# Layer norm apply split between VectorE and ScalarE in a fused FFN, attention, FFN kernel

## The chip, the cores and the metric

The kernel runs on the 8 cores of one Trainium2 chip. Each core computes one of the 8 sequences by itself (1024 tokens of 256 features); the cores exchange nothing. The metric is the device time in microseconds of the slowest of the 8 cores.

## What is computed

```python
x = x + 0.5 * ffn(layernorm(x), w_gate, w_up, w_down)
x = x + attention(layernorm(x), qkv_w, qkv_b, out_w, out_b)
x = x + 0.5 * ffn(layernorm(x), w_gate, w_up, w_down)

def layernorm(x):          # no gain, no bias
    return (x - mean(x)) / sqrt(var(x) + 1e-5)
def ffn(x, wg, wu, wd):    # hidden size 768
    return (silu(x @ wg.T) * (x @ wu.T)) @ wd.T
def attention(x):          # causal linear attention, 16 heads of 16
    q1, k1 = elu(q) + 1, elu(k) + 1
    return (q1 . cumsum(k1 v)) / (q1 . cumsum(k1) + 1e-6) @ out_w + out_b
```

## The kernel before

A core works on two halves of 512 tokens, and a half is four token tiles of 128 rows (one token per partition, 256 features along the free axis). There are six layer norms, numbered `at` = 1 to 6: halves 0 and 1 of the first FFN (1, 2), of the attention (3, 4) and of the second FFN (5, 6). Each is a chain over the engines:

- VectorE (`ln_stats`): four BN_STATS (L558), then six operations on 128x4 columns, up to `var_eps` (L573).
- GpSimd (`pow_rstd`, L326): `rstd` = `var_eps` to the power of -0.5.
- VectorE (`ln_apply`, L582): four TENSOR_SCALAR, (x - mean) * rstd, each into one token tile of `xn`. The semaphore `xn_ready` rises after tile 1 and after tile 3.
- TensorE (`transpose_xn`, L929): four transposes of tiles 0 and 1, then four of tiles 2 and 3, each group behind its own count of `xn_ready`.
- ScalarE (`copy_xt`, L426) copies the transposes out of PSUM as the high float16 part, and VectorE (`lo_of_xt`, L593) makes the low part. Projections and FFN products read both.

A step of the FFN is one of 24 blocks of 128 hidden features for one half: TensorE makes gate and up (L915), ScalarE the silu (L435), VectorE `h` = silu * up (L604), ScalarE the high float16 part of `h` (L440), GpSimd the low part (L351), and TensorE adds the block into the down product (L982). `gate(steps)` on ScalarE issues for each step the silu and then the copy L440, which waits until VectorE has made that step's `h`.

The order on every engine is written out by hand, in one function `program` per engine, and an engine executes strictly in this order. On TensorE `transpose_xn` of norm 2 stands between the up product of step 3 and the down product of step 1; that of norm 3 between the down product of step 6 and the gate product of step 9; that of norm 6 between the down products of steps 15 and 16. On ScalarE `copy_xt` of the same norms stands behind `gate` of step 3, 8 and 17. On VectorE `ln_apply` of norm 2 stands ahead of a reduction over a weight (`largest(0, ...)`, L725), two bias columns and `h` of step 3; that of norm 3 ahead of `h` of step 8; that of norm 6 ahead of `h` of step 17.

`keep_clock` issues products of zeros to keep TensorE active. GpSimd and VectorE operate at the same time on several stretches, so some rows of `xn` are long.

Of the kernel before, what the change touches and what calls it, by code (L numbers as in the profile page):

```python
# [1 line left out]

# [6 lines left out]
ALU = mybir.AluOpType  # L24
ACT = mybir.ActivationFunctionType
# [3 lines left out]
P = 128  # L29
# [4 lines left out]
T = HALF // P  # L34
# [36 lines left out]
N_LN = 6  # L71
# [8 lines left out]
def build(nc, x, w_gate, w_up, w_down, w_qkv, b_cols, b_v, w_out, b_out, out):  # L80
# [3 lines left out]
    with ExitStack() as ctx:  # L84
        def sb(name, shape, dt=FP32):
            return ctx.enter_context(nc.sbuf_tensor(name, shape, dt))

        def sem(name):
            return ctx.enter_context(nc.semaphore(name))
# [48 lines left out]
        xin = sb("xin", [P, 2, T, E])  # L138
        xr = sb("xr", [P, 2, T, E])
        xb = sb("xb", [P, 2, T, E])  # L140
        xn = sb("xn", [P, T, E])
# [6 lines left out]
        mean = sb("mean", [P, T])  # L148
        var_eps = sb("var_eps", [P, T])
        rstd = sb("rstd", [P, T])  # L150
        silu = sb("silu", [P, 2, HALF])
        hT = sb("hT", [P, 2, KF, HALF])
        h32 = sb("h32", [P, 2, HALF])
# [42 lines left out]
        mean_done = sem("mean_done")  # L196
        var_ready = sem("var_ready")
        rstd_ready = sem("rstd_ready")
        xn_ready = sem("xn_ready")
        xt_done = sem("xt_done")  # L200
        xt_copied = sem("xt_copied")
        xt_lo_done = sem("xt_lo_done")
# [205 lines left out]
        def _(act):  # L408
# [5 lines left out]
            def hi_of_attention_weights():  # L414
                for w, w16, loaded in ((wqkv, wqkv16, att_w_loaded[0]), (wo, wo16, att_w_loaded[1])):

                    act.wait_ge(loaded, 16)
                    nc.scalar.activation(w16[:, :, 0, :], w[:, :, :], ACT.Copy, scale=W_UP).then_inc(att_hi_done, 1)

            def copy_xt(split, h, at):  # L420
                for i in range(2):
                    tok = slice(i * PAIR, i * PAIR + PAIR)
                    dst = xT16[:, h, :, 0, tok] if split else xT[:, h, :, tok]

                    act.wait_ge(xt_done, 2 * (at - 1) + i + 1)
                    nc.scalar.activation(dst, ps[:, XT_BANK[(at - 1) % N_LN] + i, :].rearrange("p (k n) -> p k n", k=KE),  # L426
                                         ACT.Copy).then_inc(xt_copied, 1)

            def gate(split, b, steps):
                for n in steps:  # L430
                    s = n % NS
                    act.wait_ge(gate_done, b * N_GU + (n + 1))

                    act.wait_ge(h_done, b * N_GU + (n - 1 + 2))
                    nc.scalar.activation(silu[:, n % 2, :], ps[:, GATE, :], ACT.Silu,  # L435
                                         scale=W_SCALE / XN_UP).then_inc(silu_done, 1)
                    if split:

                        act.wait_ge(h_done, b * N_GU + (n + 1 + 2))
                        nc.scalar.activation(hT16[:, s // KF, s % KF, 0, :], h32[:, n % 2, :],  # L440
                                             ACT.Copy).then_inc(h_hi_done, 1)

            def elu_parts(split, b, h):

                c_att = 1.0 / (XN_UP * (W_UP if split else 1.0))
                for j in range(4):
                    src = ps[:, PROJ_BANK[j], :]
                    act.wait_ge(proj_done, b * N_PROJ + (4 * h + j + 1))

                    act.wait_ge(kq_done, b * N_PROJ + (4 * h + j - 1 + 2))  # L450
                    if j % 2 == 0:
                        nc.scalar.activation(elu_m[:, 0, :], src, ACT.Relu, bias=minus_bqk[:, j:j + 1],
                                             scale=-c_att).then_inc(relu_done, 1)
                    else:

                        act.wait_ge(min_done, b * 4 + (2 * h + j // 2 + 1))
                    nc.scalar.activation(elu_r[:, j % 2, :], src, ACT.Relu, bias=bqk[:, j:j + 1], scale=c_att)
                    if j % 2 == 0:

                        act.wait_ge(relu_done, b * 4 + (2 * h + j // 2 + 1))  # L460
                    nc.scalar.activation(elu_e[:, j % 2, :], elu_m[:, j % 2, :], ACT.Exp,  # L461
                                         scale=c_att if j % 2 else -1.0).then_inc(elu_done, 1)
                for f in range(KE):

                    act.wait_ge(kq_done, b * N_PROJ + (4 * h + f + 1 + 2))
                    nc.scalar.activation(qz[:, f, 0, :], qT[:, f, :], ACT.Copy,
                                         scale=parity[:, 0:1]).then_inc(qz_done, 1)

            def copy_k(b, h):
                for i in range(2):  # L470

                    act.wait_ge(kt_done, b * N_VP + (2 * h + i + 1))
                    nc.scalar.activation(k_tok[:, 2 * i:2 * i + 2, :],
                                         ps[:, V_BANK[h] + i, :].rearrange("p (t e) -> p t e", t=2),
                                         ACT.Copy).then_inc(ktok_done, 1)

            def copy_den(b, h):
                for f in range(KE):

                    act.wait_ge(den_done, b * 4 + (2 * h + f + 1))  # L480
                    nc.scalar.activation(den[:, f, :], ps[:, GATE + f, :], ACT.Identity,
                                         bias=den_eps[:, 0:1]).then_inc(den_copied, 1)

            def hi_of_o(split, b, n):
                if split:
                    tok = slice(n % T * P, n % T * P + P)

                    act.wait_ge(o_done, b * N_CH + (n + 1))
                    nc.scalar.activation(oT16[:, :, 0, tok], o32[:, :, tok], ACT.Copy).then_inc(o_hi_done, 1)  # L489

            def load_table(func):

                nc.scalar.activation(spare_act[:, 0:1], zero[:, 0:1], func)

            def program(split, b):
                ln = b * N_LN
                copy_xt(split, 0, ln + 1)
                gate(split, b, (0, 1, 2))
                if split:
                    hi_of_attention_weights()  # L500
                gate(split, b, (3,))
                copy_xt(split, 1, ln + 2)
                gate(split, b, range(4, 9))
                copy_xt(split, 0, ln + 3)
                gate(split, b, (9, 10))
                load_table(ACT.Exp)
                elu_parts(split, b, 0)
                load_table(ACT.Silu)
                copy_k(b, 0)
                gate(split, b, (11,))  # L510
                copy_den(b, 0)
                load_table(ACT.Exp)
                for n in range(T):
                    hi_of_o(split, b, n)
                copy_xt(split, 1, ln + 4)
                elu_parts(split, b, 1)
                load_table(ACT.Silu)
                copy_k(b, 1)
                copy_den(b, 1)
                copy_xt(split, 0, ln + 5)  # L520
                hi_of_o(split, b, 4)
                gate(split, b, (12,))
                hi_of_o(split, b, 5)
                gate(split, b, (13,))
                hi_of_o(split, b, 6)
                hi_of_o(split, b, 7)
                gate(split, b, (14, 15, 16, 17))
                copy_xt(split, 1, ln + 6)
                gate(split, b, range(18, 2 * NS))

# [14 lines left out]
        def _(dve):  # L545
# [29 lines left out]

            def ln_apply(src, at):
                dve.wait_ge(rstd_ready, at)
                if at > 1:

                    dve.wait_ge(xt_done, 2 * (at - 1))  # L580
                for t in range(T):
                    last = nc.vector.tensor_scalar(xn[:, t, :], src[:, t, :], mean[:, t:t + 1],  # L582
                                                   rstd[:, t:t + 1], ALU.subtract, ALU.mult)
                    if t % 2:
                        last.then_inc(xn_ready, 1)

            def lo_of_xt(split, h, at):
                if split:
# [320 lines left out]
        def _(pe):  # L909
# [12 lines left out]

            def transpose_xn(at):
                for i in range(2):
                    pe.wait_ge(xn_ready, 2 * (at - 1) + i + 1)
                    for f in range(KE):
                        for t in (2 * i, 2 * i + 1):
                            col = f * PAIR + (t % 2) * P
                            last = nc.tensor.transpose(ps[:, XT_BANK[(at - 1) % N_LN] + i, col:col + P],  # L929
                                                       xn[:, t, f * P:f * P + P], ident[:, :])  # L930
                    last.then_inc(xt_done, 1)
# [383 lines left out]
```

## Time and profile before

| | us |
|---|---|
| three runs, slowest core | 189.31, 191.28, 192.99 |
| median | 191.28 |
| profiled execution, span of the slowest core (core 3) | 191.6 |
| the spans of all cores in it | 179.0 to 191.6 |
| TensorE busy in the span (matmul) | 157.5 |
| VectorE busy | 118.8 |
| ScalarE busy | 67.1 |
| GpSimd busy | 58.1 |

The page gives busy time by engine, then a picture of the span in 40 slices of 4.8 us (tenths of busy time; the row PEclk is TensorE's granted clock in tenths), and the chain of work that ended last. The timeline gives rows as: start us, duration us, engine, line, operation, out<-in with shapes, count, and in brackets how long the engine had been idle before and what released it. A row with a count merges neighbouring instructions of one line.

### The profile page before, as it was taken

To read this page: it belongs to the slowest core of one execution; us is meant where nothing else is said; L and a number is where in the kernel's file an instruction comes from. 1 tells how busy PE (TensorE), PEld (TensorE's weight loads), DVE (VectorE), ACT (ScalarE), POOL (GpSimd) and SP (SyncE) were. 2 spreads that over 40 slices of the span, in tenths; PEclk is the share of its full clock that TensorE was granted. 3 is DMA by queue.
4 is the path that set the end of the run, shared out by engine and by line. 5 is a ranking of instruction groups with operands and counts; after the bars stand their busy time and mean duration, and the time that the engine had idled before them with its cause. 6 is when DMAs were issued, how large, how long until landed. Compare 5 with 4: busy or idle time off the path is not lost.

```text
span 191.6 us, 4388 instructions; the slowest of 8 cores (179.0 to 191.6 us)
## 1 busy us (share of the span) xinstructions
PE 157.5 (82%) x1897; PEld 90.2 (47%) x1897; DVE 118.8 (62%) x242; ACT 67.1 (35%) x113; POOL 58.1 (30%) x64
## 2 busy tenths in 40 slices
PE   7300699699789999899799997999999999999800
PEld 2100434446243655577474653655567556355500
DVE  2303748985872496569974799944572588783230
ACT  3030234364347695500024952312123233444200
POOL 2007105335444229411312267003033060244000
PEclk9955579889999999999999888655788888888855
DMA  5998100000000000000000000000000000300003
GB/s 133 269 286 242 56 0 2 3 0 0 0 0 3 2 0 3 0 3 7 5 0 3 0 2 3 3 0 3 3 3 3 0 0 0 109 0 3 0 28 94
DMA packets 4504, 6.11 MB, mean 32 GB/s; under 512 B 384, under 2 KB 3712, under 8 KB 4480
## 3 DMA queue, kind: packets, MB, share of 16 engines
q1 hardware_dynamic: 4480, 5.77, 10.3%
q8 instruction: 17, 0.28, 0.6%
q14 instruction: 7, 0.06, 0.1%
HBM read 4.72 MB, written 1.05 MB: 30 GB/s over the span
## 4 chain that ended last, share of the span: by engine, by line
PE 45%; DVE 25%; issue 15%; ACT 8%; POOL 4%; POOLq 0%; DVEq 0%; ACTq 0%
PE ps L915 22%; PE ps L982 6%; DVE xn L582 6%; PE ps L1095 4%; PE ps L1047 3%; PE ps L929 3%; DVE stats L558 3%; PE ps L1069 2%; DVE scores L664 2%; DVE h L604 2%; DVE xr L623 2%; DVE kcum L657 2%; ACT elu_e L461 2%; DVE rden L683 2%; PE ps L1077 2%
## 5 line engine op out<-in xcount | busy, mean ns | idle before, releaser
L351 POOL TENSOR_TENSOR hT<-h,hT 128x512 f16<-128x512 f32 x22 | 26.2, 1194 | 54.8 <-ACT hT L440 54.8
L915 PE MATMUL ps<-xT,wg 128*128 128x512 f16 x96 | 30.1, 444 | 0.6 <-ACT silu L435 0.3
L915 PE MATMUL ps<-xT,wu 128*128 128x512 f16 x96 | 28.1, 420 | 1.3 <-DVE h L604 1.3
L440 ACT ACTIVATE hT<-h 128x512 f16<-128x512 f32 x24 | 15.1, 630 | 38.6 <-DVE h L604 38.6
L982 PE MATMUL ps<-wd,hT 128*128 128x256 f16 x192 | 27.7, 295 | 0.3 <-DVE hT L616 0.2
L604 DVE SCALAR_TENSOR_TENSOR h<-ps,silu 128x512 f32<-128x512 f32 x24 | 16.5, 689 | 16.6 <-ACT silu L435 8.6
L982 PEld LDWEIGHTS ps<-wd,hT 128*128 128x128 f16 x192 | 19.6, 105 | 8.0 <-issue 2.7
L929 PE MATMUL ps<-ident,xn 128*128 128x128 f32 x48 | 8.5, 318 | 17.4 <-DVE xn L582 17.2
L435 ACT ACTIVATE silu<-ps 128x512 f32<-128x512 f32 x24 | 14.2, 590 | 15.7 <-PE ps L915 15.6
L915 PEld LDWEIGHTS ps<-xT,wu 128*128 128x128 f16 x96 | 9.3, 106 | 16.3 <-issue 7.6
L915 PEld LDWEIGHTS ps<-xT,wg 128*128 128x128 f16 x96 | 9.6, 107 | 13.4 <-issue 6.3
L929 PEld LDWEIGHTS ps<-ident,xn 128*128 128x128 f32 x48 | 6.0, 158 | 20.1 <-POOL v_tok L373 14.5
L683 DVE RECIPROCAL rden<-den 128x256 f32<-128x256 f32 x8 | 13.9, 1742 | 0.0
L582 DVE TENSOR_SCALAR xn<-xin,mean,rstd 128x256 f32<-128x256 f32 x8 | 6.3, 852 | 11.8 <-POOL rstd L326 11.8
L1047 PE MATMUL ps<-qz,kT 32*64 32x128 f32 x256 | 12.5, 318 | 0.1
L921 PE MATMUL ps<-zeros 128*128 128x512 f16 x33 | 11.4, 497 | 1.4 <-POOL zeros L304 1.4
L1095 PE MATMUL ps<-scores,v_tok 64*32 64x64 f32 x512 | 12.0, 239 | 0.5 <-DVE scores L664 0.4
L489 ACT ACTIVATE oT<-o 128x256 f16<-128x256 f32 x8 | 3.3, 417 | 24.7 <-DVE o L691 24.7
L359 POOL TENSOR_TENSOR oT<-o,oT 128x256 f16<-128x256 f32 x8 | 5.4, 671 | 20.9 <-ACT oT L489 20.9
L426 ACT ACTIVATE xT<-ps 128x512 f16<-128x512 f32 x12 | 6.6, 588 | 13.8 <-PE ps L929 13.8
L915 PE MATMUL ps<-xT,wqkv 128*128 128x512 f16 x48 | 10.9, 384 | 0.4 <-ACT silu L435 0.2
L593 DVE TENSOR_TENSOR xT<-ps,xT 128x512 f16<-128x512 f32 x12 | 7.7, 679 | 4.2 <-ACT xT L426 4.2
(96 smaller groups left out, 220.8 us busy)
## 6 DMA issues: line engine op xcount, KB each, us to landing
xin<-x SPq DMA_DIRECT2D x4, 256.0 KB, 8.3
out<-xr SPq DMA_DIRECT2D x4, 256.0 KB, 2.5
wg<-w_gate SPq DMA_DIRECT2D x1, 768.0 KB, 8.1
wu<-w_up SPq DMA_DIRECT2D x1, 768.0 KB, 10.5
wd<-w_down SPq DMA_DIRECT2D x1, 768.0 KB, 13.0
wqkv<-w_qkv SPq DMA_DIRECT2D x1, 768.0 KB, 11.5
wo<-w_out SPq DMA_DIRECT2D x1, 256.0 KB, 11.4
bv<-b_v SPq DMA_DIRECT2D x1, 128.0 KB, 7.0
```

The source lines that it names most:

```text
L351: nc.gpsimd.tensor_tensor(hT16[:, s // KF, s % KF, 1, :], h32[:, n % 2, :], hT16[:, s // KF, s % KF, 0, :], ALU.subtract).then_inc(h_lo_do ...
L435: nc.scalar.activation(silu[:, n % 2, :], ps[:, GATE, :], ACT.Silu, scale=W_SCALE / XN_UP).then_inc(silu_done, 1)
L440: nc.scalar.activation(hT16[:, s // KF, s % KF, 0, :], h32[:, n % 2, :], ACT.Copy).then_inc(h_hi_done, 1)
L582: last = nc.vector.tensor_scalar(xn[:, t, :], src[:, t, :], mean[:, t:t + 1], rstd[:, t:t + 1], ALU.subtract, ALU.mult)
L604: nc.vector.scalar_tensor_tensor(out=h32[:, n % 2, :] if split else hT[:, s // KF, s % KF, :], in0=ps[:, UP, :], scalar=W_SCALE * (H_UP if ...
L683: nc.vector.reciprocal(rden[:, :, tok], den[:, :, tok]).then_inc(rden_ready, 1)
L915: last = nc.tensor.matmul(dst, stationary, moving, start=(i == 0), stop=(i == len(terms) - 1))
L921: nc.tensor.matmul(ps[:, bank, :], zeros16[:, 0:P], zeros16[:, :], start=True, stop=True)
L929: last = nc.tensor.transpose(ps[:, XT_BANK[(at - 1) % N_LN] + i, col:col + P], xn[:, t, f * P:f * P + P], ident[:, :])
L982: last = nc.tensor.matmul(dst, part, (wd16 if split else wd)[:, k, :], start=(k == 0 and r == 0 and t % 2 == 0), stop=(k == KF - 1), skip_ ...
L1047: last = nc.tensor.matmul(ps[a * SUB:a * SUB + SUB, SC + g % 2, col:col + P], kT[rows, f, at:at + SUB], qz[rows, f, :, at:at + SUB], start ...
L1095: last = nc.tensor.matmul(ps[GROUP * g:GROUP * g + GROUP, NUM, col:col + SUB], v_padded(keys, c, 8 * f + 2 * g + v), scores[keys, n % 2, g ...
```

## The change

Tiles 0 and 1 of each norm are applied by VectorE as before. Tiles 2 and 3 are applied by ScalarE, as Identity(rstd * x + shift) with `shift` = -mean * rstd, a 128x4 column that VectorE makes with one more SCALAR_TENSOR_TENSOR ahead of its own two tiles. Two semaphores, `xn_front` (VectorE) and `xn_back` (ScalarE), take the place of `xn_ready`; TensorE's transposes keep their place and their order and wait for the one and then for the other.

```diff
+            def ln_apply_back(at):
+                src = (xin[:, 0], xin[:, 1], xr[:, 0], xr[:, 1], xr[:, 0], xr[:, 1])[(at - 1) % N_LN]
+
+                act.wait_ge(shift_ready, at)
+                if at > 1:
+
+                    act.wait_ge(xt_done, 2 * (at - 1))
+                for t in (2, 3):
+                    last = nc.scalar.activation(xn[:, t, :], src[:, t, :], ACT.Identity, bias=shift[:, t:t + 1],
+                                                scale=rstd[:, t:t + 1])
+                last.then_inc(xn_back, 1)
...
             def program(split, b):
                 ln = b * N_LN
+                ln_apply_back(ln + 1)
                 copy_xt(split, 0, ln + 1)
                 gate(split, b, (0, 1, 2))
                 if split:
                     hi_of_attention_weights()
                 gate(split, b, (3,))
+                ln_apply_back(ln + 2)
                 copy_xt(split, 1, ln + 2)
                 gate(split, b, range(4, 9))
+                ln_apply_back(ln + 3)
                 copy_xt(split, 0, ln + 3)
                 gate(split, b, (9, 10))
...
-                for n in range(T):
+                for n in range(T - 1):
                     hi_of_o(split, b, n)
+                ln_apply_back(ln + 4)
+                hi_of_o(split, b, T - 1)
                 copy_xt(split, 1, ln + 4)
...
+                ln_apply_back(ln + 5)
                 copy_xt(split, 0, ln + 5)
...
                 gate(split, b, (14, 15, 16, 17))
+                ln_apply_back(ln + 6)
                 copy_xt(split, 1, ln + 6)
...
             def ln_apply(src, at):
                 dve.wait_ge(rstd_ready, at)
+                nc.vector.scalar_tensor_tensor(out=shift[:, :], in0=mean[:, :], scalar=-1.0, in1=rstd[:, :],
+                                               op0=ALU.mult, op1=ALU.mult).then_inc(shift_ready, 1)
                 if at > 1:
 
                     dve.wait_ge(xt_done, 2 * (at - 1))
-                for t in range(T):
+                for t in range(2):
                     last = nc.vector.tensor_scalar(xn[:, t, :], src[:, t, :], mean[:, t:t + 1],
                                                    rstd[:, t:t + 1], ALU.subtract, ALU.mult)
-                    if t % 2:
-                        last.then_inc(xn_ready, 1)
+                last.then_inc(xn_front, 1)
...
             def transpose_xn(at):
                 for i in range(2):
-                    pe.wait_ge(xn_ready, 2 * (at - 1) + i + 1)
+                    pe.wait_ge((xn_front, xn_back)[i], at)
```

ScalarE's order around norm 2, as the difference of its rows (`silu` is L435 and `hT` the copy L440 of one step; the last such pair ahead of the new row is step 3, the one behind it is step 4):

```order
-L418 ACTIVATE wqkv<-wqkv 128x2x768
-L418 ACTIVATE wo<-wo 128x2x256
+L406 ACTIVATE wqkv<-wqkv 128x2x768
+L406 ACTIVATE wo<-wo 128x2x256
 L435 ACTIVATE silu<-ps 128x512
 L440 ACTIVATE hT<-h 128x512
+L416 ACTIVATE xn<-xin,shift,rstd 128x256 x2
 L426 ACTIVATE xT<-ps 128x2x256 x2
 L435 ACTIVATE silu<-ps 128x512
```

The two new activations stand behind the copy of step 3's `h` (the rows of L418 and L406 are the same statements under another line number). Around norm 3, where the pair ahead of the new row is step 8 (norm 6 reads the same, behind step 17):

```order
 L435 ACTIVATE silu<-ps 128x512
 L440 ACTIVATE hT<-h 128x512
+L416 ACTIVATE xn<-xr,shift,rstd 128x256 x2
 L426 ACTIVATE xT<-ps 128x2x256 x2
 L435 ACTIVATE silu<-ps 128x512
```

Here too they stand behind the copy of `h` and ahead of the copies of the transposes. VectorE around norm 2 and the `h` of step 3, before:

```order
35 L604 SCALAR_TENSOR_TENSOR h<-ps,silu 128x512
36 L582 TENSOR_SCALAR xn<-xin,mean,rstd 128x256 x4
37 L725 TENSOR_REDUCE absmax<-wg 128x1
38 L720 TENSOR_SCALAR minus_bqk<-bqk 128x4
39 L721 TENSOR_SCALAR bqk_up<-bqk 128x4
40 L604 SCALAR_TENSOR_TENSOR h<-ps,silu 128x512
```

and the same place of the changed kernel:

```order
36 L612 SCALAR_TENSOR_TENSOR h<-ps,silu 128x512
37 L585 SCALAR_TENSOR_TENSOR shift<-mean,rstd 128x4
38 L591 TENSOR_SCALAR xn<-xin,mean,rstd 128x256 x2
39 L733 TENSOR_REDUCE absmax<-wg 128x1
40 L728 TENSOR_SCALAR minus_bqk<-bqk 128x4
41 L729 TENSOR_SCALAR bqk_up<-bqk 128x4
42 L612 SCALAR_TENSOR_TENSOR h<-ps,silu 128x512
```

Between `rstd` and the next `h` VectorE now has one small product and two tiles, where it had four tiles; the reduction and the bias columns keep their place.

## Rows read from the trace of the kernel before

**Rows 1.** The page: busy time, TensorE's granted clock by slice, chain by engine.
```profile
PE 157.5 (82%) x1897; PEld 90.2 (47%) x1897; DVE 118.8 (62%) x242; ACT 67.1 (35%) x113; POOL 58.1 (30%) x64
...
PEclk9955579889999999999999888655788888888855
...
PE 45%; DVE 25%; issue 15%; ACT 8%; POOL 4%; POOLq 0%; DVEq 0%; ACTq 0%
```

**Rows 2.** Waits of TensorE: who waited for whom, total us, times, longest us.
```profile
PE ps L929 <- DVE xn L582: 17.2, 3, 14.0
```

**Rows 3.** Timeline of core 3 around norm 2 (start us, us, engine, line).
```profile
32.85 3.04 DVE L582 TENSOR_SCALAR xn<-xin,mean,rstd 128x256 f32<-128x256 f32 x4 [0.49 <-POOL rstd L326]
...
35.30 1.30 PE L929 MATMUL ps<-ident,xn 128*128 128x128 f32 x8 [1.85 <-DVE xn L582]
35.81 1.74 DVE L725 TENSOR_REDUCE absmax<-wg 128x1 f32<-128x1536 int32 x1
...
36.44 1.87 PE L982 MATMUL ps<-wd,hT 128*128 128x256 f16 x8
...
37.62 0.68 DVE L604 SCALAR_TENSOR_TENSOR h<-ps,silu 128x512 f32<-128x512 f32 x1
...
38.33 0.63 ACT L440 ACTIVATE hT<-h 128x512 f16<-128x512 f32 x1 [2.93 <-DVE h L604]
...
40.72 1.04 PE L982 MATMUL ps<-wd,hT 128*128 128x256 f16 x8
```

**Rows 4.** Groups of ScalarE by shape: count | busy us, mean ns | idle.
```profile
L440 ACT ACTIVATE hT<-h 128x512 f16<-128x512 f32 x24 | 15.1, 630 | 38.6 <-DVE h L604 38.6
L435 ACT ACTIVATE silu<-ps 128x512 f32<-128x512 f32 x24 | 14.2, 590 | 15.7 <-PE ps L915 15.6
...
L489 ACT ACTIVATE oT<-o 128x256 f16<-128x256 f32 x8 | 3.3, 417 | 24.7 <-DVE o L691 24.7
L481 ACT ACTIVATE den<-ps,den_eps 128x512 f32<-128x512 f32 x4 | 2.7, 687 | 5.8 <-PE ps L1110 5.8
...
L466 ACT ACTIVATE qz<-qT,parity 128x512 f32<-128x512 f32 x4 | 2.7, 729 | 0.0
```

**Rows 5.** Windows of TensorE: window, length, busy (instructions), granted clock, DMA share, GB/s.
```profile
20.50:26.00 5.50, 5.31 (x17) 0.50 0.03 12
36.50:39.70 3.20, 3.20 (x13) 0.50 0.03 5
```

**Rows 6.** Timeline of core 3 around norm 3.
```profile
52.09 2.22 DVE L582 TENSOR_SCALAR xn<-xr,mean,rstd 128x256 f32<-128x256 f32 x4 [0.48 <-POOL rstd L326]
...
53.72 1.30 PE L929 MATMUL ps<-ident,xn 128*128 128x128 f32 x8
...
54.94 0.63 ACT L440 ACTIVATE hT<-h 128x512 f16<-128x512 f32 x1 [2.19 <-DVE h L604]
...
56.43 0.60 ACT L435 ACTIVATE silu<-ps 128x512 f32<-128x512 f32 x1
```

**Rows 7.** Timeline of core 3 around norm 6.
```profile
156.56 2.22 DVE L582 TENSOR_SCALAR xn<-xr,mean,rstd 128x256 f32<-128x256 f32 x4 [0.49 <-POOL rstd L326]
...
158.24 1.35 PE L929 MATMUL ps<-ident,xn 128*128 128x128 f32 x8
...
159.42 0.63 ACT L440 ACTIVATE hT<-h 128x512 f16<-128x512 f32 x1 [2.20 <-DVE h L604]
...
162.07 1.21 PE L915 MATMUL ps<-xT,wg 128*128 128x512 f16 x4
```

**Rows 8.** Timeline of core 3 around norm 5.
```profile
111.86 3.39 POOL L343 TENSOR_TENSOR z<-qT,kcum 128x512 f32<-128x512 f32 x2 [3.75 <-DVE kcum L657]
...
114.29 0.98 DVE L564 TENSOR_TENSOR mean<-stats 128x4 f32<-128x4 f32 x1
...
116.94 2.34 POOL L331 TENSOR_TENSOR xb<-xr,bo 128x1024 f32<-128x1024 f32 x1
...
117.01 3.40 DVE L582 TENSOR_SCALAR xn<-xr,mean,rstd 128x256 f32<-128x256 f32 x4
```

**Rows 9.** Timeline around norm 4, where nothing holds the four tiles up.
```profile
94.22 1.37 DVE L582 TENSOR_SCALAR xn<-xr,mean,rstd 128x256 f32<-128x256 f32 x4
```

**Rows 10.** Cores: span and mean granted clock of TensorE.
```profile
core 0: 181.9 us, clock 0.920
...
core 5: 186.6 us, clock 0.888
```

More of the change, by code:

```diff
@@ L150, in build @@
         rstd = sb("rstd", [P, T])
+        shift = sb("shift", [P, T])
         silu = sb("silu", [P, 2, HALF])
@@ L198, in build @@
         rstd_ready = sem("rstd_ready")
-        xn_ready = sem("xn_ready")
+        shift_ready = sem("shift_ready")
+        xn_front = sem("xn_front")
+        xn_back = sem("xn_back")
         xt_done = sem("xt_done")
```

## The prediction

> **What bounds the kernel now.** The page first: TensorE is busy 82% of the span, and the chain that ended last lies 45% on TensorE, 25% on VectorE, 8% on ScalarE [rows 1]. So an FFN stretch runs at TensorE's pace, and a norm interrupts it. TensorE's waits show the interruption: its largest releaser is the apply (`xn`, L582), 17.2 us in 3 waits, 14.0 of them at the start, where the input is still arriving [rows 2]. Then the timeline of each norm, which shows what stands around the four tiles. In norm 2 the tiles take 3.04 us, and TensorE's transposes begin at 35.30, once two are there, after 1.85 us of idleness; the `h` of step 3 comes at 37.62 and its copy on ScalarE only at 38.33 [rows 3]. The reader should keep this order of times: transposes first, the copy of `h` 3 us later. The change puts tiles 2 and 3 behind that copy.
>
> **Price of the parts.** VectorE loses two TENSOR_SCALAR per norm; free of disturbance four take 1.37 us, so about 0.33 each, 0.65 for the pair [rows 9]. It gains one 128x4 product ahead of the front pair. The small columns of `ln_stats` take about 0.1 us each from start to start, and the nearest bad row is the 128x4 TENSOR_TENSOR of 0.98 us, beside a GpSimd operation that ran until 115.25 [rows 8]. I take 0.1, with 0 to 1 as its bounds; where GpSimd holds VectorE up, the front pair is held up already, so the product mostly waits in time that is lost today.
>
> ScalarE gains two activations of 256 elements with pointers for scale and bias. None stands in the trace. Without pointers 256 elements take 417 ns; a scale pointer adds 99 (729 against 630), a bias pointer 97 (687 against 590) [rows 4], so about 610 each. As neighbours overlap by about 0.1, a pair takes 1.1 us (bounds 0.75, as without pointers, and 1.25, without overlap).
>
> TensorE and SyncE issue what they did before. No table load is added: the changed order holds none more, and Identity already runs in L481.
>
> **Norm 2, the largest term.** Order now: copy of `h` 3, back pair, copies of the transposes. On VectorE the front pair ends between 35.3 and 35.6; the reduction (1.74), two columns and `h` 3 follow. `h` 3 began 1.81 us after the reduction did, so it begins at about 37.25 where it was 37.62, and ScalarE's copy starts 0.71 later, at 37.95 [rows 3]. It occupies 0.55, the back pair 1.1: `xn_back` reaches TensorE near 39.7. TensorE has made the four front transposes by 36.2 and then waits 3.5 us, with the down product of step 1 and the gate product of step 4 queued behind; ScalarE's silu of step 4 and all that follows wait for these. What is left at 39.7 is four transposes (half of 1.30), one down product and a gate-and-up pair. From 35.30 to the next down product at 40.72 the kernel before needed 5.4 us, of which 3.2 at granted clock 0.50 [rows 3, 5]; at full clock that is 3.8, less the four transposes 3.15. So the down product of step 2 starts at 42.85 at best instead of 40.72: +2.1 us.
>
> At best, because the clock fell to its lower level (1.2 of 2.4 GHz) after an idle time of 1.85 us here, and stood there for 3.2 us of work; after the idle start of the kernel it stood there for 5.5 us of work [rows 3, 5]. The same down product takes 1.87 us there and 1.04 later [rows 3]. Behind 3.5 us of idleness I expect it lower again when work resumes, for 3.2 to 5.5 us, which costs half of that, 1.6 to 2.75; I take 2.2. Norm 2 costs **+4.3** (bounds 2.1 and 4.9). Nothing later takes this up: all engines follow TensorE from here.
>
> **Norm 3.** `h` 8 stands behind the apply on VectorE. Two tiles less let ScalarE's copy start at 54.4 instead of 54.94 [rows 6]. The back pair starts at 54.95 and ends at 56.05; TensorE, whose front transposes end at 54.5, waits for it with step 9 queued behind. Four transposes (0.65) end at 56.7, the gate product of step 9 a microsecond later, and silu 9 starts at 57.75 where it was 56.43: **+1.3**. It isn't more, because silu 9 waited for ScalarE's copies of the transposes before.
>
> **Norm 6.** The same with step 17. Copy of `h` 17 at 158.9 instead of 159.42, back pair 159.45 to 160.55, four transposes (half of 1.35) until 161.25, the down products 16 and 17 at 1.05 each until 163.35; the gate product of step 18 started at 162.07 [rows 7]: **+1.3**.
>
> **Norms 1, 4, 5.** There ScalarE is idle or nearly so when `shift` is ready. In norm 5 GpSimd's addition runs until 119.28 and holds the first tile from 117.01 [rows 8], so `shift` may come only at 119.4 and the back pair at 120.5; the four front transposes (from 119.95) cover that to 120.6. In norm 4 the back pair ends at 95.5, the front transposes at 95.7. So each costs only the product on VectorE, **+0.1**, 0.3 in all. The 0.65 us that VectorE saves here is at once spent waiting: `h`, the state updates and the division wait for TensorE.
>
> The Trainium skill (SBUF — State Buffer, "SBUF: two separate sides") states that VectorE and GpSimd take a shared port pair as an exclusive lock, the loser waiting for a whole instruction, and that a VectorE operation with two SBUF inputs takes part. The trace agrees in the 0.98 us row. By it the product in norms 2 and 5 waits for GpSimd; without it the front pair waits instead, and the sum is the same within 0.3 us.
>
> The Trainium skill (ScalarE: Activation LUTs, "Rules for kernel authors") advises VectorE, not ScalarE, for plain multiply and add. Here 0.55 us a tile on ScalarE stands against 0.33 on VectorE, 0.44 a norm; by this alone six norms would cost at most 2.6 us, 194.2. My sum rests on the place in ScalarE's queue instead.
>
> **Sum.** 4.3 + 1.3 + 1.3 + 0.3 = 7.2 us. Against the profiled execution, 191.6 + 7.2 = 198.8. It lies 0.3 above the median of the runs, so **198.5** for them.
>
> **Rivals.**
> - More low clock. The idle times of 1.6 us in norms 3 and 6 come close to the 1.85 us behind which the clock fell [rows 3]. Against it: they are shorter, and the front transposes run just before them. One more stretch of 3.2 us costs 1.6: 200.1; two 201.7.
> - Norm 2 resumes at full clock. For it: the level falls in an idle gap sometimes early, sometimes not. Then its term is 2.1: 196.3.
> - Not slower by 2%. Place: the second half of the span, where core 3 shows 5 to 6 tenths for three slices (about 120 to 134 us) and 8 tenths up to the end [rows 1]. Core 0 has neither and ends at 181.9, core 5 the first alone and ends at 186.6 [rows 10]. So the low stretch behind norm 5 is worth 4.7 us and the 8 tenths 5.0. If the shifted program or its longer idle times spare the slowest cores one of them, the time is 193.5 to 193.8; this decides as soon as all four of the slowest cores are spared. Against it: five of eight cores had the stretch, four had the 8 tenths. Beside it the Trainium skill (TensorE: Matmul & The Clock Gate, "Seeing it yourself") ascribes 13/16 of the clock to a current limit that engages once three cores of a die run dense products.
> - Faster. The front and back pairs run side by side, and TensorE gets `xn_back` early in all norms. At most this gives 0.65 us of VectorE time per norm, 3.9: 187.4. The order of ScalarE speaks against it in three norms, and the waits for TensorE in the others.
>
> **How the numbers follow.** My forecast has 0.48, more low clock 0.25, full clock in norm 2 0.12, the levels of the second half 0.12, faster 0.03. This kernel's measurement can tell about 2% from no change, so 195.1 and above is slower: 0.48 + 0.25 + 0.12 = 0.85. The clock case is the same within 2%, 0.12; faster is 0.03. The range leaves out the last two cases and the far end of the first rival: 194.5 to 202.0.
>
> **What would show it.** In norm 2 TensorE should be idle for 3 to 4 us between the fourth and fifth transpose, released by ScalarE's `xn`, and the clock be low behind it; in norms 3 and 6 for about 1.5 us. ScalarE's `xn` should take about 0.6 each, and VectorE's `h` of steps 3, 8, 17 come 0.3 to 0.5 earlier against the start of its apply. In norms 1, 4 and 5 the eight transposes should run without a gap. I am wrong if TensorE does not wait between the transposes of norm 2, if a back pair runs ahead of the copy of `h`, or if the slowest core's clock in the second half changes.

## The result, and the profile after

| | before | changed |
|---|---|---|
| four runs each, slowest core, us | 189.31 to 192.99, median 191.00 | 199.61 to 203.31, median 202.01 |
| ratio | | 1.054, interval 1.038 to 1.070 |
| in a second session: ratio | | 1.043, interval 1.037 to 1.048 |
| profiled execution, span of the slowest core | 191.6 (core 3) | 199.8 (core 7) |

The change makes the kernel slower by 4 to 5%. The first ratio leaves out executions in which half of the chip stood at a lower clock than the other half; two of the changed kernel's four remain, so its interval is wide. The second session is the run `c_after` below, whose kernel is the changed one unaltered.

Around norm 2 the timeline of core 7 answers to [rows 3]:

```profile
30.80 1.11 DVE L585 SCALAR_TENSOR_TENSOR shift<-mean,rstd 128x4 f32<-128x4 f32 x1 [0.48 <-POOL rstd L314]
...
33.39 1.74 DVE L733 TENSOR_REDUCE absmax<-wg 128x1 f32<-128x1536 int32 x1
...
33.52 0.66 PE L937 MATMUL ps<-ident,xn 128*128 128x128 f32 x4 [2.12 <-DVE xn L591]
...
35.19 0.68 DVE L612 SCALAR_TENSOR_TENSOR h<-ps,silu 128x512 f32<-128x512 f32 x1
...
35.91 0.63 ACT L440 ACTIVATE hT<-h 128x512 f16<-128x512 f32 x1 [2.56 <-DVE h L612]
...
36.44 1.07 ACT L416 ACTIVATE xn<-xin,shift,rstd 128x256 f32<-128x256 f32 x2
...
37.57 1.11 PE L937 MATMUL ps<-ident,xn 128*128 128x128 f32 x4 [3.39 <-ACT xn L416]
...
38.48 1.92 PE L990 MATMUL ps<-wd,hT 128*128 128x256 f16 x8
...
43.58 1.04 PE L990 MATMUL ps<-wd,hT 128*128 128x256 f16 x8
```

The chain reads downward: reduction, `h` 3, its copy, ScalarE's two tiles, and only then the fifth transpose, after 3.39 us of idleness. From the first transpose to the down product of step 2 it is 43.58 - 33.52 = 10.06 us, where it was 40.72 - 35.30 = 5.42 [rows 3]: +4.6. The four front transposes came 0.3 later, too: 2.72 us behind VectorE's first instruction of the apply (33.52 - 30.80), where it was 2.45, because the small product took 1.11 us there. The windows of the same core show the clock as in [rows 5]:

```profile
37.50:43.30 5.80, 5.73 (x20) 0.50 0.01 3
43.60:46.00 2.40, 2.40 (x17) 1.00 0.00 0
```

All the work from the fifth transpose to the next down product ran at the lower level, 5.8 us instead of 3.2. This isn't so on every core. The stage takes 10.0 us on three of them, the slowest core among them, and 8.5 to 8.8 on the other five. There the low stretch began within the wait, and about 3 us of it fell on work.

Norm 3 (compare [rows 6]) and norm 6 (compare [rows 7]), same view:

```profile
54.95 0.17 DVE L585 SCALAR_TENSOR_TENSOR shift<-mean,rstd 128x4 f32<-128x4 f32 x1 [0.48 <-POOL rstd L314]
...
57.77 1.07 ACT L416 ACTIVATE xn<-xr,shift,rstd 128x256 f32<-128x256 f32 x2
...
58.90 0.66 PE L937 MATMUL ps<-ident,xn 128*128 128x128 f32 x4 [1.58 <-ACT xn L416]
...
60.46 0.60 ACT L435 ACTIVATE silu<-ps 128x512 f32<-128x512 f32 x1 [0.27 <-PE ps L923]
...
163.38 0.16 DVE L585 SCALAR_TENSOR_TENSOR shift<-mean,rstd 128x4 f32<-128x4 f32 x1 [0.49 <-POOL rstd L314]
...
167.33 0.75 PE L937 MATMUL ps<-ident,xn 128*128 128x128 f32 x4 [1.49 <-ACT xn L416]
...
170.00 1.23 PE L923 MATMUL ps<-xT,wg 128*128 128x512 f16 x4
```

From VectorE's first instruction of the apply to silu 9 it is 5.51 us, where it was 4.34: +1.2. To the gate product of step 18 it is 6.62, where it was 5.51: +1.1.

TensorE's waits over the whole program, with the one of [rows 2] and the new one:

```profile
PE ps L937 <- DVE xn L591: 17.0, 5, 12.9
PE ps L937 <- ACT xn L416: 6.5, 3, 3.4
```

ScalarE's tiles by shape (compare [rows 4]) took 589 ns each, a pair 1.07 to 1.09:

```profile
L416 ACT ACTIVATE xn<-xr,shift,rstd 128x256 f32<-128x256 f32 x8 | 4.3, 589 | 2.9 <-DVE shift L585 2.9
```

The stages shown add up to 4.6 + 0.3 + 1.2 + 1.1 = 7.2; norms 4 and 5 add 0.2 each (from VectorE's first instruction to the first transpose 0.95 after 0.78, and 3.10 after 2.90), norm 1 nothing. That is 7.6 us. There is more low clock besides, seen only in windows of every core. Two windows show it, 52 to 64 us and 84 to 100 us, first core 4, then core 7 of the changed kernel:

```profile
52.00:64.00 12.00, 8.95 (x40) 0.86 0.00 0
84.00:100.00 16.00, 14.11 (x457) 1.00 0.02 4
...
52.00:64.00 12.00, 8.75 (x45) 1.00 0.00 0
84.00:100.00 16.00, 15.11 (x388) 0.79 0.02 4
```

A mean of 0.86 over 12 us is one stretch of 3.4 us at the lower level (0.14 of 12, doubled), and 0.79 over 16 is one of 6.7. Three cores of the changed kernel have it in the first window, three in the second; the other two stand at 0.81 throughout. In the second session four cores have it in the first window and four in the second, none in both. Of the eight cores of the kernel before, none has it in either. The price is read from the time between the first transposes of norms 3 and 4. It was 41.1 to 41.6 us on the eight cores before, and it is 44.1 on all six that have one of the two stretches. Of these 3.0 us 1.1 is norm 3 (counted from its first transpose) and 0.2 norm 4, so about 1.7 is left for the stretch. For the short stretch that is half of its length, as if TensorE were the pace throughout. The long one costs no more, though half of it would be 3.4.

The two slowest cores (core 3 before, core 7 changed) can also be set side by side from norm to norm, from first transpose to first transpose:

| | before | changed | difference |
|---|---|---|---|
| start to norm 2 | 35.30 | 33.52 | -1.8 |
| norm 2 to 3 | 18.42 | 23.14 | +4.7 |
| norm 3 to 4 | 41.28 | 44.07 | +2.8 |
| norm 4 to 5 | 24.91 | 24.95 | 0.0 |
| norm 5 to 6 | 38.34 | 39.41 | +1.1 |
| norm 6 to the end | 33.38 | 34.66 | +1.3 |

The sum is the 8.1 us between the spans. In the first row the two executions differ, not the kernels: VectorE's apply of norm 2 itself began 2.05 us earlier. In the row of norm 5 to 6 the low stretch was longer (17 us instead of 14), in the last row norm 6 is 1.1.

### The profile page after: what moved, and what is told of

The parts are those of the page before. It is cut to its first block, busy times and chain, and to the rows that moved or that the text cites. A ratio compares the mean times of both kernels' runs of the same rounds, so it can differ in the third digit from the quotient of the medians.

```text
span 199.8 us, 4394 instructions; the slowest of 8 cores (189.4 to 199.8 us)
## 1 busy us (share of the span) xinstructions
PE 160.9 (81%) x1897; PEld 93.1 (47%) x1897; DVE 116.8 (58%) x236; ACT 73.7 (37%) x125; POOL 58.2 (29%) x64
## 4 chain that ended last, share of the span: by engine, by line
PE 45%; DVE 25%; issue 15%; ACT 8%; POOL 4%; POOLq 0%; ACTq 0%; DVEq 0%
PE ps L923 21%; PE ps L990 7%; PE ps L937 4%; PE ps L1103 4%; PE ps L1055 3%; DVE xn L591 3%; DVE h L612 3%; DVE stats L565 3%; PE ps L1077 3%; DVE scores L672 2%; DVE shift L585 2%; DVE xr L631 2%; DVE kcum L665 2%; ACT elu_e L461 2%; DVE rden L691 2%
## 5 line engine op out<-in xcount | busy, mean ns | idle before, releaser
L923 PE MATMUL ps<-xT,wg 128*128 128x512 f16 x96 | 29.3, 435 | 0.3 <-issue 0.2
L440 ACT ACTIVATE hT<-h 128x512 f16<-128x512 f32 x24 | 15.1, 630 | 37.7 <-DVE h L612 37.7
L990 PE MATMUL ps<-wd,hT 128*128 128x256 f16 x192 | 28.8, 304 | 0.1
L937 PE MATMUL ps<-ident,xn 128*128 128x128 f32 x48 | 9.6, 350 | 23.4 <-DVE xn L591 17.0
L990 PEld LDWEIGHTS ps<-wd,hT 128*128 128x128 f16 x192 | 20.2, 108 | 8.5 <-issue 3.4
L435 ACT ACTIVATE silu<-ps 128x512 f32<-128x512 f32 x24 | 14.2, 590 | 18.7 <-PE ps L923 18.7
L937 PEld LDWEIGHTS ps<-ident,xn 128*128 128x128 f32 x48 | 6.9, 177 | 26.1 <-POOL v_tok L361 13.4
L1055 PE MATMUL ps<-qz,kT 32*64 32x128 f32 x256 | 13.0, 328 | 0.1
L1103 PE MATMUL ps<-scores,v_tok 64*32 64x64 f32 x512 | 12.5, 249 | 0.4 <-DVE scores L672 0.4
L672 DVE TENSOR_TENSOR scores<-ps,causal_sub 128x1024 f32<-128x1024 f32 x8 | 9.8, 1219 | 1.9 <-PE ps L1055 1.9
L585 DVE SCALAR_TENSOR_TENSOR shift<-mean,rstd 128x4 f32<-128x4 f32 x6 | 4.1, 691 | 10.8 <-POOL rstd L314 10.8
## 6 DMA issues: line engine op xcount, KB each, us to landing
wu<-w_up SPq DMA_DIRECT2D x1, 768.0 KB, 10.1
```

Of the source, the lines that this page charges most:

```text
L672: nc.vector.tensor_tensor(scores[:, n % 2].rearrange("p w g f v q -> p (w g f v) q"), ps[:, SC:SC + 2, :].rearrange("p w (x q) -> p (w x) ...
L923: last = nc.tensor.matmul(dst, stationary, moving, start=(i == 0), stop=(i == len(terms) - 1))
L990: last = nc.tensor.matmul(dst, part, (wd16 if split else wd)[:, k, :], start=(k == 0 and r == 0 and t % 2 == 0), stop=(k == KF - 1), skip_ ...
L1055: last = nc.tensor.matmul(ps[a * SUB:a * SUB + SUB, SC + g % 2, col:col + P], kT[rows, f, at:at + SUB], qz[rows, f, :, at:at + SUB], start ...
L1103: last = nc.tensor.matmul(ps[GROUP * g:GROUP * g + GROUP, NUM, col:col + SUB], v_padded(keys, c, 8 * f + 2 * g + v), scores[keys, n % 2, g ...
```

## The experiments

The changed kernel is called "after" here. Ratios are to the kernel before, run beside on the same chip, so that all can be compared.

**Only ScalarE's place.** In norms 2, 3 and 6 the pair stands ahead of the copy of `h`.

```diff
                     nc.scalar.activation(silu[:, n % 2, :], ps[:, GATE, :], ACT.Silu,
                                          scale=W_SCALE / XN_UP).then_inc(silu_done, 1)
+                    if back is not None and n == steps[-1]:
+                        ln_apply_back(back)
                     if split:
...
-                gate(split, b, (3,))
-                ln_apply_back(ln + 2)
+                gate(split, b, (3,), ln + 2)
```

> The changed kernel with one thing moved: in norms 2, 3 and 6 ScalarE's pair of tiles stands between the silu and the copy of h of steps 3, 8 and 17, so it no longer waits for that h. Queue-place theory: TensorE's waits for ScalarE's xn fall from 6.5 us to under 1 us, from the first transpose of norm 2 to the down product of step 2 it takes 5.5 to 6.5 us (before 5.4, changed 10.1), and the time goes back to 190 to 193 us. Rival, that ScalarE's tiles or VectorE's product cost the time themselves wherever they stand: it stays at 198 us or more.

Ratio 1.003 (0.997 to 1.008), 188.9 us. The time is below the 190 to 193 expected, but the kernel before took only 189.5 on this chip. The timeline around norm 2:

```profile
35.21 0.66 PE L936 MATMUL ps<-ident,xn 128*128 128x128 f32 x4 [2.12 <-DVE xn L590]
...
36.07 1.08 PE L936 MATMUL ps<-ident,xn 128*128 128x128 f32 x4 [0.20 <-ACT xn L416]
36.95 1.91 PE L989 MATMUL ps<-wd,hT 128*128 128x256 f16 x8
...
40.84 1.04 PE L989 MATMUL ps<-wd,hT 128*128 128x256 f16 x8
```

The wait is 0.20 instead of 3.39, the stage 5.63 instead of 10.06 us. The same two activations and the same product are in this kernel. So neither the work on ScalarE nor the product makes the loss; the place does.

**Only the wait.** The kernel before, with TensorE's second four transposes held back until ScalarE's copy of `h`.

```diff
                     pe.wait_ge(xn_ready, 2 * (at - 1) + i + 1)
+                    step = {2: 3, 3: 8, 0: 17}.get(at % N_LN)
+                    if i == 1 and step is not None and at <= N_LN:
+                        pe.wait_ge(h_hi_done, step + 1)
```

> The kernel before, all four tiles on VectorE, with one wait more: in norms 2, 3 and 6 TensorE makes the second four transposes only after ScalarE's copy of h of steps 3, 8 and 17. Queue-place theory: this wait alone, 1.1 us shorter a time because no pair runs on ScalarE, gives about 3.6 us in norm 2 (low clock included) and 0.3 to 0.8 in each of the others, 195 to 197 us. Rival, that moving the work costs the time: 191 us.

192.97 us where the kernel before took 189.51: +3.5, and no interval. That is less than expected, 195 to 197. This chip was 1.5 us faster, but the step too is smaller than the 4.2 to 5.2 that the parts of the expectation give. TensorE's row:

```profile
40.07 1.09 PE L932 MATMUL ps<-ident,xn 128*128 128x128 f32 x4 [3.14 <-ACT hT L440]
...
45.21 1.04 PE L985 MATMUL ps<-wd,hT 128*128 128x256 f16 x8
```

With the first transpose at 36.27 the stage is 8.94 us, 1.1 shorter than in "after". Only 0.25 of it is the wait (3.14 after 3.39): the pair on ScalarE is gone, but `h` 3 comes later, because VectorE has four tiles ahead of it. The other 0.9 is work behind the wait (5.14 us after 6.01), of which less fell on the lower clock. So with all tiles on VectorE the wait by itself makes most of norm 2's loss, 3.5 of 4.6 us. Of the loss of the whole kernel, 8 to 10 us, it makes less than half.

**Only the clock.** "After", with products of zeros in the wait of norm 2.

```diff
+                    if i == 1 and at == 2:
+                        keep_clock(NUM, 8)
                     pe.wait_ge((xn_front, xn_back)[i], at)
```

> The changed kernel with 8 products of zeros on TensorE (128x512) between the fourth and the fifth transpose of norm 2, in the time in which it waits. If part of norm 2's loss is the clock that is low when work resumes, the clock is back at 1.0 earlier, and from the first transpose to the down product of step 2 it takes 7.5 to 8.8 us instead of 10.1; the time falls by 1.3 to 2.5 us. If the loss is the wait alone, it stays at 10.1 and the time doesn't change.

Ratio 1.028 (1.017 to 1.040), against 1.043 (1.037 to 1.048) of "after" in the second session. The intervals just touch, so the gain in time is likely and not shown; the stage shows it. Timeline, then windows:

```profile
34.22 1.12 PE L939 MATMUL ps<-ident,xn 128*128 128x128 f32 x4 [2.12 <-DVE xn L591]
35.13 3.14 PE L929 MATMUL ps<-zeros 128*128 128x512 f16 x8
38.27 0.66 PE L939 MATMUL ps<-ident,xn 128*128 128x128 f32 x4
38.77 1.04 PE L992 MATMUL ps<-wd,hT 128*128 128x256 f16 x8
...
41.37 1.04 PE L992 MATMUL ps<-wd,hT 128*128 128x256 f16 x8
```

```profile
34.20:38.00 3.80, 3.78 (x12) 0.55 0.00 0
38.30:42.00 3.70, 3.70 (x26) 1.00 0.02 4
```

The lower level now falls into the wait, and the work behind it runs at full clock: 7.15 us instead of 10.06, less than the 7.5 expected at best, and 7.14 to 7.19 on all eight cores. On the slowest core of "after" the clock behind the wait thus costs 2.9 us, on the five cores whose low stretch began earlier 1.4 to 1.6. The kernel before pays for the clock here as well: its stage took 5.42 us on six cores, and 3.92 on the two that had no low stretch behind norm 2. At full clock on both sides the wait costs 7.15 - 3.92 = 3.2 us, and the clock 1.4 more than it did before: together the +4.6.

**The norms apart.** Three kernels split only some norms and leave the others to VectorE (the helper returns at once for a norm outside the set, and TensorE waits for VectorE there).

```diff
             def ln_apply_back(at):
+                if (at - 1) % N_LN + 1 not in (2,):
+                    return
...
+                on_act = (at - 1) % N_LN + 1 in (2,)
...
-                for t in range(2):
+                for t in range(2 if on_act else T):
```

> Only norm 2 is split between the engines, the other five are as in the kernel before. Additive theory: norm 2 alone carries 4.6 of the loss, 195 to 196.5 us, with the same 10.1 us from the first transpose of norm 2 to the down product of step 2. Rival, that the loss is spread over the norms or sits in the later clock: under 193.5 or over 198 us.

Norm 2 alone: ratio 1.031 (1.022 to 1.041), 195.54 us. The time lies in the expected range, but the kernel before took 189.51 here, so the step is 6.0 us and not 4.6. The stage was shorter than the 10.1 expected, 8.8 us on the slowest core (34.30 to 43.11) and 10.0 on one core only: a low stretch of 6.8 us began within the wait. What makes up for it is the later stretch. Every one of the eight cores has one of 6.8 us between 84 and 106 us, where the kernel before has none, and none has one behind norm 3. On the seven that have it ahead of norm 4, norm 3 to 4 takes 42.6 to 43.0 us instead of 41.1 to 41.6. So the later stretch comes with norm 2's wait, and it is part of norm 2's price.

> Only norms 3 and 6 are split between the engines. Additive theory: 1.2 + 1.1 us, ratio 1.01 to 1.015; with a low stretch of the clock behind norm 3 in the slowest core 1.6 more, up to 1.022. Rival, that norm 2's loss is all that counts: ratio 1.00.

Norms 3 and 6: ratio 1.010 (1.005 to 1.015), the lower end of what was expected. Seven of the eight cores have a stretch of 3.4 us behind norm 3.

> Only norms 1, 4 and 5 are split, where the eight transposes ran without a gap in the changed kernel. Theory: they cost only the small product, ratio 1.000 to 1.005. Rival, that they bring on low clock or gain VectorE's saved 0.65 us each: above 1.01 or below 0.995.

Norms 1, 4 and 5: ratio 1.006 (1.001 to 1.011), just above the range of the theory and far from the rival's gain: the 0.65 us of VectorE's time bring nothing. Two of its eight cores have a stretch of 6.8 us between 81 and 91 us, though no wait was added.

> The changed kernel again, beside the others on one chip. Additive theory: 4.6 (norm 2) + 1.2 (norm 3) + 1.1 (norm 6) and up to two further low stretches of the clock at 1.6 each, against 189.5 to 191: 197 to 201 us, ratio 1.035 to 1.055.

All of them: 1.043. The three parts, measured on two chips, add up to 1.031 + 0.010 + 0.006 = 1.047, inside its interval of 1.037 to 1.048. So about two thirds of the loss come with norm 2.

**What the pair waits for.** "After", with VectorE's reduction (and the two short bias columns) behind `h` 3.

```diff
+                step(3)
                 if split:
                     largest(0, wg[:, :, :].bitcast(I32))
                 biases(split, b)
-                step(3)
```

> The changed kernel with VectorE's reduction over the gate weight (1.74 us) and the bias columns moved behind h of step 3. If ScalarE's back pair of norm 2 waits for this h, TensorE's wait between the fourth and the fifth transpose falls by 1.7 to 1.9 us, from 3.4 to about 1.5, and the ratio from 1.043 to 1.02 to 1.035, the more so where the clock stays up. If the wait has another cause it stays at 3.4.

Ratio 1.027 (1.020 to 1.034). TensorE's rows in norm 2:

```profile
36.87 0.66 PE L937 MATMUL ps<-ident,xn 128*128 128x128 f32 x4 [2.12 <-DVE xn L591]
39.12 1.11 PE L937 MATMUL ps<-ident,xn 128*128 128x128 f32 x4 [1.59 <-ACT xn L416]
```

The wait falls by 1.80, the length of what was moved. An instruction on a third engine set it.

**The product alone.** The kernel before, with the 128x4 product in every norm and its result unused.

```diff
                 dve.wait_ge(rstd_ready, at)
+                nc.vector.scalar_tensor_tensor(out=shift[:, :], in0=mean[:, :], scalar=-1.0, in1=rstd[:, :],
+                                               op0=ALU.mult, op1=ALU.mult)
```

> The kernel before with the small product (128x4, two inputs from SBUF) ahead of the four tiles in every norm, its result unused. Estimate: 0.08 us in norms 1, 3, 4 and 6, and in norm 2 0.1 to 0.4, as it waits for GpSimd there: ratio 1.000 to 1.004. Rival, that the product explains the loss of the kernel that splits norms 1, 4 and 5 alone: ratio 1.005 to 1.01.

Ratio 1.018 (1.012 to 1.024), above both. The trace doesn't explain it: in norm 2 the eight transposes run together as before, with a wait of 1.71 us (1.85 in [rows 3]). In its profile seven of eight cores have a low stretch behind norm 5 (five in the execution of [rows 1]) and three have another near 84 us (none there); that is a difference in clock, and no reason for it. The kernels that carry the same product and split as well cost less (1.003, 1.006), so the product's own price can't be 1.8%. Why this kernel is slower is open.

**GpSimd out of the way.** The kernel before, unsplit, with two of GpSimd's operations moved.

```diff
             nc.gpsimd.memset(zeros16[:, :], 0.0).then_inc(zeros_ready, 1)
+            nc.gpsimd.memset(ones[:, :], 1.0)
+            nc.gpsimd.memset(v_tok[:, :, :, :], 0.0)
...
-                if split:
-                    nc.gpsimd.memset(ones[:, :], 1.0)
-                    nc.gpsimd.memset(v_tok[:, :, :, :], 0.0).then_inc(consts_ready, 1)
...
-                add_b_out(b, 1)
                 lo_of_o(split, b, 4)
                 lo_of_h(split, b, (12,))
+                add_b_out(b, 1)
```

> The kernel before, with no split, but two of GpSimd's operations moved away from VectorE's apply: the memsets of ones and v_tok to the start of the kernel, and the addition of norm 5's stage behind the low part of step 12. If GpSimd holds VectorE's tiles up, the first tile of norms 1 and 5 takes 0.4 us instead of 2.3, TensorE's transposes start 1.5 to 2.0 us earlier in each, and the time falls by 2 to 4 us: ratio 0.98 to 0.99. If the long tiles are only a slow first access, they stay at 2.3 us and the ratio at 1.00.

Ratio 0.966 (0.959 to 0.973), more than the 0.98 to 0.99 expected. Norm 1, then norm 5 (compare [rows 8]):

```profile
18.47 1.06 POOL L328 TENSOR_TENSOR rstd<-var_eps,minus_half 128x4 f32<-128x4 f32 x1
19.57 1.38 DVE L581 TENSOR_SCALAR xn<-xin,mean,rstd 128x256 f32<-128x256 f32 x4 [12.71 <-POOL rstd L328]
20.45 1.94 PE L928 MATMUL ps<-ident,xn 128*128 128x128 f32 x8 [13.81 <-DVE xn L581]
...
116.99 1.38 DVE L581 TENSOR_SCALAR xn<-xr,mean,rstd 128x256 f32<-128x256 f32 x4
...
118.24 1.09 PE L928 MATMUL ps<-ident,xn 128*128 128x128 f32 x8
```

Four tiles take 1.38 us in both, instead of 3.31 and 3.40: they were held by GpSimd, not long by themselves. Norm 5 gains 1.65 us up to the first transpose (1.25 after 2.90), 0.9% of the time. Norm 1 gains nothing, since GpSimd's chain to `rstd` now begins with the memsets and `rstd` comes 1.9 us later; that half of the expectation failed. For the rest of the 3.4% the profile shows clock: in the window from 116 to 140 us all eight cores stand at 1.00, while five of eight stood at 0.63 to 0.72 before. The difference of two cores in [rows 10] puts that stretch at 4.7 us. That the earlier transposes keep the clock up is argued from this one profile, and no run tests it by itself.

**Both together.** The split in its better place, with GpSimd's two moves.

> The split with ScalarE's pair ahead of the copy of h, together with the two moves of GpSimd's operations (memsets to the start, norm 5's addition later). If the split in its better place gives or costs nothing, the ratio is that of the two moves alone, 0.96 to 0.972. If the split helps once GpSimd is out of the way, it is below 0.96; if its small product costs, 0.97 to 0.98.

Ratio 0.961 (0.955 to 0.966). It overlaps the 0.966 of the moves alone, so whether the split gives something there isn't settled.

**The best version.** As the one above, but with the memsets behind VectorE's casts of the weights instead of at the start.

```diff
                 if split:
+                    pool.wait_ge(wd16_ready, 1)
                     nc.gpsimd.memset(ones[:, :], 1.0)
```

> The split with ScalarE's pair ahead of the copy of h, norm 5's addition later on GpSimd, and the memsets of ones and v_tok not at the start but behind norm 1's rstd and VectorE's casts of the weights. Held-tile theory: rstd of norm 1 comes at 16.5 us again (18.5 with the memsets first), VectorE's first tile takes 0.4 us, TensorE's first transposes start near 18.7 instead of 20.5, and the ratio is 0.945 to 0.958. If the start is bound by something else, 0.96 as with the memsets first.

Ratio 0.944 (0.938 to 0.950), 179.5 us, just below the range expected and faster than either kernel:

```profile
16.96 1.06 POOL L314 TENSOR_TENSOR rstd<-var_eps,minus_half 128x4 f32<-128x4 f32 x1
18.06 0.16 DVE L585 SCALAR_TENSOR_TENSOR shift<-mean,rstd 128x4 f32<-128x4 f32 x1 [12.06 <-POOL rstd L314]
18.14 0.73 DVE L591 TENSOR_SCALAR xn<-xin,mean,rstd 128x256 f32<-128x256 f32 x2
...
19.01 1.94 PE L937 MATMUL ps<-ident,xn 128*128 128x128 f32 x8 [12.56 <-DVE xn L591]
```

From VectorE's first instruction to the first transpose 0.95 us, where "after" took 2.81.

## Why the prediction was right or wrong

- **Direction and mechanism: right.** TensorE waits between the fourth and fifth transpose, 3.39 us against 3.5 forecast, and the copy of `h` in ScalarE's queue is why: taking the pair from behind it removes the loss (1.003), moving `h` 3 forward by 1.8 us shortens the wait by 1.8, and the wait alone brings most of norm 2's loss. The other signs held too: idle times of 1.58 and 1.49 us in norms 3 and 6, and `h` 3 at 4.39 us behind the start of the apply instead of 4.77.
- **Norm 2: right on the slowest core, by two terms that missed a little in opposite ways.** +4.6 against +4.3. At full clock the stage costs 1.7 (7.15 - 5.42) where the sum had 2.1. The low clock behind the wait costs 2.9, where it had 2.2 with 2.75 as the bound, as the stretch covered 5.8 us of work and not at most 5.5. That the clock is low when work resumes was right for all eight cores. On five of them it cost less, and the stage 3.1 to 3.3 more than the usual 5.4. The sum has one value for a stage that comes in two lengths, and it fits the longer one, which the slowest core had.
- **Norms 3 and 6: right.** +1.2 and +1.1 against +1.3 each; 1.010 for the two. The pair took 1.08 against 1.1.
- **Norms 1, 4, 5: right in the stages** (0.2 us in norm 4, 0.2 in norm 5, together 0.4 against 0.3), with a ratio of 1.006 that allows 0.3 to 2.1 us.
- **The product.** Its row is 1.11 us long in norm 2 and 2.31 in norm 5, beside GpSimd's operations, and 0.16 us in norm 1 beside a memset. The bounds given were 0 to 1, so both long rows lie outside them. But most of it fell, as forecast, in time in which the front pair was held up before: the first transposes came 0.3 and 0.2 us later. The 0.3 of norm 2 is not in the sum. That the Trainium skill (SBUF — State Buffer, "SBUF: two separate sides") lets an operation with two SBUF inputs collide only with a GpSimd operation that reads SBUF agrees with all three.
- **What failed: the forecast's case without further low clock.** The sum of 7.2 us is near the 7.6 of the stages, but the time rose by 10.3 in the first session (0.0539 of 191.0) and 8.1 in the second (0.0426 of 189.6). With the 1.7 us of one more low stretch the stages give 9.3, between the two. The rest of the difference between the sessions is open. The first rival, one more low stretch, should have been the likeliest case: in the two windows shown, all six cores that weren't at 0.81, and all eight in the second session, have exactly one. It got 0.25. Its price was nearly right (1.6), its reason only half: half of these stretches lie behind norm 3, the others 30 us later, ahead of norm 4. The kernel that splits norm 2 alone has the later one on all eight cores, so it comes with norm 2's wait, which no rival had. I argued that the front transposes would part the idle times; they did not protect.
- **Span against time.** An execution takes longer than its slowest core's span: 201.47 us with a span of 199.8, so 1.7 more. The span of 191.6 thus belongs to an execution of about 193, one of the longer ones. To take 0.3 off the sum was still right for the median, which the change is added to: 191.0 + 7.2 = 198.2, near the 198.5 given. The median of 202.01 came out at the very edge of the range, 202.0, and that of the second session, 198.3, next to the forecast, where the kernel before was 1.4 us faster. So 198.5 is partly luck.
- **The 13/16 of the clock.** In the changed kernel's profile two cores stood at 0.81 from 48 us on and two more from 109 us on, in that of the second session none, and both kernels were slower than before. So the rival in which the levels of the second half spare the slowest cores did not come about. One sign of being wrong did, in small: the slowest core's low stretch behind norm 5 was 17 us long instead of 14. That the limit of the Trainium skill (TensorE: Matmul & The Clock Gate, "Seeing it yourself") engages once three cores of a die run dense products isn't borne out by the kernel before, where two cores of each die (four cores, half of the chip) stood at 0.81 from 104 us on and the other two did not.

## What to carry to other kernels

Work that moves to an idle engine takes a place in that engine's queue, and the instruction ahead of it, with all that this one waits for, becomes its dependency: read the order around the new rows before the busy shares. Where it must be moved, put it ahead of the next instruction that waits for a late result; here this place was worth 4% (1.043 against 1.003). Before splitting an operation that looks slow, ask whether it is slow or held: two of the long tiles were waiting for GpSimd, and moving GpSimd's work gave 3% without any split, of which the norm's earlier start is 0.9%; for the rest the profile shows a stretch of low clock that is gone.

## What the hardware showed beyond this

On the slowest core the lower clock level costs nearly as much again as the idle time ahead of it. A wait of 3.4 us was followed by work that took 2.9 us longer than at full clock, and eight products of zeros in the wait took that back without delaying anything. On the cores where the low stretch began within the same wait it cost 1.4 to 1.6. Waits also go with low stretches tens of microseconds later. The wait of norm 2 alone was followed by one of 6.8 us at 84 to 106 us on every core, 45 us and more behind it, and the split of norms 3 and 6 by one of 3.4 us right behind norm 3 on seven of eight. With both waits, each core of both profiles had one or the other, apart from the two at 0.81. But the later one also shows on two or three of eight cores in kernels without an added wait, so a wait isn't its only cause, and the runs don't tell what picks the place. And with 1.65 us less ahead of norm 5's transposes no core had the stretch of 10 to 14 us at the lower level behind them, which five of eight had before.
